# Gate and dispatch as one streaming stage, and output rows finished in slot order inside the experts

**Profile.** One profiled execution on the slowest core, in us unless ns is written; L12 is line 12 of the kernel. 1 busy time (PEld: TensorE's weight loads), 2 busy tenths in 40 slices (PEclk: granted clock), 3 DMA queues, 4 the chain that ended last, 5 costly groups with the idle time before them and its releaser, 6 DMA issues. The chain is left out here.

```text
span 3617.6 us, 60841 instructions
## 1 busy us (share of the span) xinstructions
PE 2530.7 (70%) x8999; PEld 1688.8 (47%) x8999; DVE 2182.1 (60%) x10315; ACT 1911.8 (53%) x5026; POOL 1910.2 (53%) x1977
## 2 busy tenths in 40 slices
PE   6747777776767777767777677572079999999700
PEld 5623444343434344434434344462068888888600
DVE  6566666666666676666666675696434444444378
ACT  3555656565565666666655666561035444544444
POOL 3077777777777777777777777103700000000176
PEclk9967776777776776776667778655589999999955
DMA  6666665666666565656565554231222222221143
GB/s 193 175 180 171 172 172 165 175 170 171 174 165 179 166 180 165 177 154 165 153 162 156 155 142 107 71 89 50 81 82 65 65 71 71 65 65 59 36 131 121
DMA packets 429323, 476.07 MB, mean 132 GB/s; under 512 B 72836, under 2 KB 355006, under 8 KB 429080
## 3 DMA queue, kind: packets, MB, share of 16 engines
q0 software_dynamic: 95024, 260.48, 26.2%
q1 hardware_dynamic: 307075, 187.04, 17.8%
q10 hardware_dynamic: 26980, 26.23, 2.4%
HBM read 401.56 MB, written 77.24 MB: 132 GB/s over the span
## 5 line engine op out<-in xcount | busy, mean ns | idle before, releaser
L636 POOL DMA_INDIRECT gathered<-node_rows,chunk_src x1664 | 1590.5, 956 | 613.6 <-issue 461.8
L1025 PE MATMUL sums<-gathered,onehot 128*128 128x257 f32 x3328 | 1414.9, 551 | 478.1 <-DVE node_sums L878 202.6
L1025 PEld LDWEIGHTS sums<-gathered,onehot 128*128 128x128 f32 x3328 | 753.3, 261 | 957.2 <-issue 407.7
L955 ACT ACTIVATE onehot<-dist,prob,neg_prob 128x128 f32<-128x128 f32 x1664 | 805.8, 484 | 505.7 <-PE sums L1025 499.1
L878 DVE TENSOR_TENSOR node_sums<-sums,node_sums 128x257 f32 x1560 | 648.1, 415 | 65.4 <-DVE node_sums L878 34.5
L944 ACT ACTIVATE dist<-iota,neg_pos 128x128 f32<-128x128 f32 x1664 | 643.4, 387 | 8.2 <-issue 8.1
L1564 POOL DMA_DIRECT2D expert_out<-slot_y x64 | 45.6, 717 | 752.0 <-DVE slot_y L1535 727.8
L726 DVE CUSTOM_DVE_ANT_0 edge_rows<-edge_rows,we_attn 128x128 f32<-128x128 f32 x1568 | 433.0, 281 | 6.3 <-DMA edge_rows<-in_edge_attr 6.1
L1507 DVE TENSOR_TENSOR h_low<-h_raw,h_high 128x512 fp32r<-128x512 f32 x256 | 175.3, 690 | 426.2 <-ACT h_high L1480 426.2
L1477 ACT ACTIVATE h_raw<-exp_psH,b1s 128x512 f32<-128x512 f32 x256 | 176.5, 689 | 254.0 <-PE exp_psH L1430 228.4
L875 DVE SCALAR_TENSOR_TENSOR node_sums<-node_sums,factor,sums 128x257 f32 x104 | 50.1, 482 | 418.4 <-PE sums L1025 230.8
(11 more groups left out here) (224 smaller groups left out, 3178.4 us busy)
## 6 DMA issues: line engine op xcount, KB each, us to landing
edge_rows<-in_edge_attr SPq DMA_DIRECT2D x195, 512.0 KB
gathered<-node_rows,chunk_src POOLq DMA_INDIRECT x1664
expert_rows<-zeros SPq DMA_DIRECT2D x64, 256.0 KB
w_raw<-in_L_ffn_w SPq DMA_DIRECT2D x16, 1024.0 KB, 5.8
slot_rows<-expert_rows SPq DMA_DIRECT2D x32, 512.0 KB, 4.0
expert_out<-slot_y POOLq DMA_DIRECT2D x64, 256.0 KB, 2.8
gate_x<-in_x SPq DMA_DIRECT2D x97, 128.0 KB, 2.2
out<-out_row SPq DMA_DIRECT2D x97, 128.0 KB, 1.9
```

The lines of the kernel that those rows point to most:

```text
L636: pool.indirect_dma_start(rows[i][:, g, 0:W], None, D["table"][:, :], bass.IndirectOffsetOnAxis(idx[i][:, g:g + 1], 0)).then_inc(gathered[ ...
L955: nc.scalar.activation(onehot[:, g % RING, :], dist[:, g % RING, :], ACT.Relu, scale=neg_prob[i][:, g:g + 1], bias=prob[i][:, g:g + 1]).th ...
L1025: nc.tensor.matmul(sums[g % RING][:, 0:S], onehot[:, g % RING, :], rows[i][:, g, 0:S], start=True, stop=True).then_inc(step_summed, 1)
```

**Timings so far.**

| what | value |
|---|---|
| median of 3 runs (lowest to highest) | 3617.58 us (3614.93 to 3621.16) |
| profiled execution, its own time | 3619.29 us |
| its span in the trace | 3617.6 us |
| gate: start of its first VectorE instruction (L1182) | 2305.4 us |
| experts: starts of the first and last matmul of the first product (L1430) | 2644.8 and 3403.7 us |
| busy: PE, DVE, ACT, POOL | 70%, 60%, 53%, 53% of the span |
| L1290, 98 scatters of the dispatch | 96.5 us busy on POOL, 242.3 us idle before them |

**Task.**

```python
x = x + _L0_gnn_ref(_layernorm(x), edge_index, edge_attr_128, ...)     # 12500 nodes x 256, 200000 edges
x = x + _L0_ffn_ref(_layernorm(x)[None], gate_w, ...)[0]

def _L0_ffn_ref(h, gate_w, gate_b, w1, b1, w2, b2):                    # E = 8 experts, 256 -> 1024 -> 256
    C = max(1, math.ceil(CAPACITY_FACTOR * T / E))                     # 1.25 * 12500 / 8, rounded up
    logits = x @ gate_w + gate_b
    probs = jax.nn.softmax(logits, axis=-1)
    idx = jnp.argmax(probs, axis=-1)
    prb = jnp.take_along_axis(probs, idx[:, None], axis=1)[:, 0]
    one_hot = jax.nn.one_hot(idx, E)
    pos = (jnp.cumsum(one_hot, axis=0) * one_hot).sum(-1).astype(jnp.int32) - 1
    kept = pos < C
    buf = jnp.zeros((E, C, D)).at[idx, where(kept, pos, C)].set(x, mode='drop')
    hmid = jax.nn.relu(jnp.einsum('ecd,edf->ecf', buf, w1) + b1[:, None, :])
    ybuf = jnp.einsum('ecf,efd->ecd', hmid, w2) + b2[:, None, :]
    y_tok = ybuf[idx, minimum(pos, C - 1)] * (prb * kept)[:, None]
    return jnp.nan_to_num(y_tok, nan=0.0, posinf=10000.0, neginf=-10000.0)
```

**Modification.**

- `gate` and `dispatch` become `route`. It goes through the tiles in batches of 7, 14 (six times) and 7, in buffers `rows` in a ring of three batches. A tile's row (the new node row, then weight, mean, 1/deviation and node number) is transposed without normalisation; the gate's weights are centred and the logits multiplied by 1/deviation. The slots of a batch come out of a running count while the next batch is worked on, and its rows are then scattered to DRAM. The plain rows are also stored to the output.
- `experts` loads rows of 260 numbers into four buffers, normalises them on VectorE, weights the product on VectorE as it leaves PSUM (`scale_y`), does the tests for what isn't finite, adds the node's row, and scatters the finished rows to the output by node number. A buffer of rows is loaded anew once its finished rows are out.
- `combine` and the DRAM tensor of expert results are gone.

```diff
+def route(nc, z, x, gate_w, gate_b, T, D, acc, out):
+    NT, E, K, U, W, R = z.node_tiles, z.experts, z.k1, z.turn, z.row, z.slot_row
+    TR, XR, RR = 3, 4, 3
+    sizes = [U] + [2 * U] * ((NT - 2 * U) // (2 * U)) + [U]
+    assert sum(sizes) == NT and z.last_rows < P
+    firsts = [sum(sizes[0:b]) for b in range(len(sizes))]
+    NB = len(sizes)
+    WEIGHT, MEAN, RSTD, ID = range(z.dim, R)
...
+            def load(b):
+                full = sizes[b] - (b == last)
+                if b >= 2:
+                    sp.wait_ge(x1_ready, end(b - 2))
+                at = firsts[b] * P
+                sp.dma_start(xb[b % 2][:, 0:full, :], x[at:at + full * P, :].rearrange("(t p) n -> p t n", p=P))\
+                  .then_inc(x_loaded[b % 2], 16)
+                if b == last:
+                    sp.dma_start(xb[b % 2][0:z.last_rows, full, :], x[(NT - 1) * P:z.nodes, :]).then_inc(x_loaded[b % 2], 16)
+            def store(b):
+                full = sizes[b] - (b == last)
+                sp.wait_ge(x1_ready, end(b))
+                at = firsts[b] * P
+                sp.dma_start(out[at:at + full * P, :].rearrange("(t p) n -> p t n", p=P), rows[b % RR][:, 0:full, 0:z.dim])\
+                  .then_inc(stored[b % RR], 16)
...
+            load(0)
...
+            load(1)
+            for b in range(NB):
+                store(b)
+                if b + 2 < NB:
+                    load(b + 2)
...
+            def relu(b, u):
+                if u == 0 and b >= RR:
+                    act.wait_ge(stored[b % RR], 16 * (uses(b, RR) - 1))
+                    act.wait_ge(sent[b % RR], sent_by(b - RR))
+                nc.scalar.activation(rows[b % RR][:, u, 0:z.dim], acc[:, (firsts[b] + u) * W:(firsts[b] + u) * W + z.dim],
+                                     ACT.Relu, scale=inv[:, firsts[b] + u:firsts[b] + u + 1]).then_inc(relu_ready, 1)
+            def copy(g):
+                act.wait_ge(x1_turned, g + 1)
+                if g >= XR:
+                    act.wait_ge(l_ready, g - XR + 1)
+                nc.scalar.copy(xT[:, g % XR, :, :], psT[g % TR][:, 0:z.dim].rearrange("p (k q) -> p k q", k=K))\
+                         .then_inc(xT_ready, 1)
+            def deviations(b):
+                k = sizes[b]
+                act.wait_ge(mv_ready, end(b))
+                if b > 0:
+                    act.wait_ge(rstd_ready, b)
+                nc.scalar.activation(std[:, 0:k], rows[b % RR][:, 0:k, RSTD], ACT.Sqrt, bias=T["eps"][:, 0:1])\
+                         .then_inc(std_ready, 1)
+            def exps(b):
+                k = sizes[b]
+                act.wait_ge(shift_ready, b + 1)
+                if b > 0:
+                    act.wait_ge(routed, b)
+                nc.scalar.activation(exped[:, 0:k, :], shifted[:, 0:k, :], ACT.Exp).then_inc(exp_ready, 1)
             act.wait_ge(inv_ready, 1)
...
+            for u in range(sizes[0]):
+                relu(0, u)
+            for b in range(NB):
+                k = sizes[b]
+                more = sizes[b + 1] if b < last else 0
+                for u in range(max(k, more)):
+                    if u < k:
+                        copy(firsts[b] + u)
+                    if u < more:
+                        relu(b + 1, u)
+                    if u == k // 2 and b > 0:
+                        exps(b - 1)
+                deviations(b)
+            exps(last)
...
+            def add(b, u):
+                if u == 0:
+                    v.wait_ge(x_loaded[b % 2], 16 * uses(b, 2) + 16 * (b == last))
+                v.wait_ge(relu_ready, firsts[b] + u + 1)
+                row = rows[b % RR][:, u, 0:z.dim]
+                nc.vector.tensor_tensor(row, row, xb[b % 2][:, u, :], ALU.add).then_inc(x1_ready, 1)
...
+                v.wait_ge(std_ready, b + 1)
+                nc.vector.reciprocal(row[:, 0:k, RSTD], std[:, 0:k]).then_inc(rstd_ready, 1)
+                v.wait_ge(rstd_ready, b + 1)
+                v.wait_ge(l_ready, end(b))
+                link(nc.vector.tensor_tensor(lg, psL[b % 2][:, 0:k * E].rearrange("p (u e) -> p u e", e=E),
+                                             wide(row[:, 0:k, RSTD]), ALU.mult))
+                nc.vector.tensor_tensor(lg, lg, gb[:, 0:k, :], ALU.add).then_inc(lg_ready, 1)
+                v.wait_ge(lg_ready, b + 1)
+                link(nc.vector.tensor_reduce(best[:, 0:k], lg, AX.X, ALU.max))
...
+                nc.vector.tensor_tensor_scan(cum_all[:, 0:E * (k + 1)], keep[k][:].rearrange("p e u -> p (e u)"),
+                                             hot_all[:, 0:E * (k + 1)], 0.0, ALU.mult, ALU.add).then_inc(hot_ready, 1)
+                v.wait_ge(hot_ready, b + 1)
+                link(nc.vector.tensor_copy(carry[:], cum[:, :, k]))
+            def give_slots(b):
+                k, row = sizes[b], rows[b % RR]
+                hot, cum = hots(k)
+                v.wait_ge(exp_ready, b + 1)
+                nc.vector.tensor_reduce(total[:, 0:k], exped[:, 0:k, :], AX.X, ALU.add).then_inc(routed, 1)
+                v.wait_ge(counted, b + 1)
+                link(nc.vector.tensor_tensor(picked[:, :, 0:k], psC[:, 0:E * k].rearrange("p (e u) -> p e u", e=E),
+                                             hot[:, :, 1:k + 1], ALU.mult))
...
+                nc.vector.scalar_tensor_tensor(out=slot[b % RR][:, 0:k], in0=over[:, 0:k], scalar=1.0,
+                                               in1=slot_f[:, 0:k], op0=ALU.subtract, op1=ALU.add).then_inc(slot_ready, 1)
+                v.wait_ge(slot_ready, b + 1)
...
+            for b in range(NB):
+                k = sizes[b]
+                for u in range(k + 2):
+                    if u < k:
+                        add(b, u)
+                    if 0 < u <= k:
+                        statistics(b, u - 1)
+                    if u > 1:
+                        gather_statistics(b, u - 2)
+                    if b > 0 and u == k // 3:
+                        choose(b - 1)
+                    if b > 0 and u == k - 2:
+                        give_slots(b - 1)
+            choose(last)
+            give_slots(last)
...
+            def count(b):
+                k = sizes[b]
+                view = lambda t: t[:, 0:E * (k + 1)].rearrange("p (e u) -> p e u", e=E)
+                pe.wait_ge(hot_ready, b + 1)
+                if b > 0:
+                    pe.wait_ge(slot_ready, b)
+                at = psC[:, 0:E * k].rearrange("p (e u) -> p e u", e=E)
+                nc.tensor.matmul(at, tri[:], view(hot_all)[:, :, 1:k + 1], start=True, stop=False)
+                nc.tensor.matmul(at, T["ones"][:], view(cum_all)[:, :, 0:k], start=False, stop=True).then_inc(counted, 1)
...
+            for b in range(NB):
+                for u in range(sizes[b]):
+                    g = firsts[b] + u
+                    pe.wait_ge(x1_ready, g + 1)
+                    if g >= TR:
+                        pe.wait_ge(xT_ready, g - TR + 1)
                     for k in range(K):
+                        op = nc.tensor.transpose(psT[g % TR][:, k * P:(k + 1) * P],
+                                                 rows[b % RR][:, u, k * P:(k + 1) * P], T["ident"][:])
+                    op.then_inc(x1_turned, 1)
+                    if g == 0:
+                        pe.wait_ge(w_centred, K)
+                    if u > 0:
+                        product(b, u - 1)
+                    if b > 0 and u == sizes[b] // 2 + 1:
+                        count(b - 1)
+                product(b, sizes[b] - 1)
+            count(last)
...
+            for b in range(NB):
+                k, row = sizes[b], rows[b % RR]
+                if b >= RR:
+                    pool.wait_ge(sent[b % RR], sent_by(b - RR))
+                nc.gpsimd.iota(row[:, 0:k, ID].bitcast(I32), pattern=[[P, k]], base=firsts[b] * P,
+                               channel_multiplier=1).then_inc(id_ready, 1)
+                pool.wait_ge(id_ready, b + 1)
+                pool.wait_ge(slot_ready, b + 1)
+                for u in range(k):
+                    pool.indirect_dma_start(D["buf"][:, :], bass.IndirectOffsetOnAxis(slot[b % RR][:, u:u + 1], 0),
+                                            row[:, u, :], None, bounds_check=E * z.slots - 1, oob_is_err=False)\
+                        .then_inc(sent[b % RR], 16)
...
-                i2 = (i * NB + b) % 2
-                if not (first and i * NB + b < 2):
-                    sp.wait_ge(x_turned, (number(m, i, b) - 1) * K1)
-                sp.dma_start(xs[i2][:], D["buf"][ds(number(m, i, b) * z.block, z.block), :]
-                             .rearrange("(t p) n -> p t n", p=P)).then_inc(x_loaded[i2], 16)
+                if not (first and i == 0):
+                    sp.wait_ge(y_saved[b % 2], 16 * TB * (NB // 2 * (2 * m + i - 1) + b // 2 + 1))
+                sp.dma_start(xs[b][:], D["buf"][ds(number(m, i, b) * z.block, z.block), :]
+                             .rearrange("(t p) n -> p t n", p=P)).then_inc(x_loaded[b], 16)
...
```

(213 more changed lines are left out.)

300 lines of the change are left out of this document (92 added, 208 removed).

**Estimate beforehand.** Serial stages bounded the kernel before; the stream was to be bound by its ring's chain, the experts slowed by TensorE's waits. 3617.6 - 180 - 105 + 60 = 3392, rounded to 3390 us, range 3325 to 3465.

**Outcome.** New time over old: 0.9397, so faster.

The kernel took 3401.55 us (median of 4 runs, 3396.62 to 3403.11), against 3619.37 us for the kernel before on the same chip: a ratio of 0.9397, with a 95% interval of 0.9381 to 0.9414. The profiled execution has a span of 3401.3 us.

| stretch | before | after | difference |
|---|---|---|---|
| up to the gate's first VectorE instruction | 2305.4 | 2305.2 | -0.2 |
| from there to the first matmul of the experts | 339.4 | 275.2 | -64.2 |
| to the last matmul of the experts (2644.8 to 3414.4; 2580.4 to 3382.3) | 769.6 | 801.9 | +32.3 |
| to the end | 203.2 | 19.0 | -184.2 |
| span | 3617.6 | 3401.3 | -216.3 |

What follows compares the result with a forecast made beforehand.

Steps and rivals of the forecast that it cites:

- The combine goes: End of the kernel: the combine, some 195 us, goes; about 18 us remain behind the last block, minus 180 us.
- The stream saves 105 us: Gate and dispatch, about 315 us to the last row sent, become one stream of 210 us: minus 105 us.
- The ring: Stream: with three batches of row buffers, ScalarE stands before the next batch's relus until the batch three earlier is sent.
- the period: Stream: sending, landing and ScalarE's copies, exponentials and slots chain to near 29 us per batch of 14, instead of 20.
- The sending: Stream: sending the rows of one batch of 14 takes about 17 us.
- ScalarE's release to the first transfer: Stream: copies, exponentials and slots take some 10 us for every batch.
- the last issue to the release: Stream: landing of a batch's sent rows takes 2 us.
- The experts grow by 60 us: Experts: VectorE's added work and later weight splits make TensorE wait, plus 60 us.
- The added work: Experts: VectorE gains normalisation, tests, select and addition on four tiles at once, about 7 us in each block.
- The wait: Experts: TensorE waits about 8 us for every expert, as VectorE splits the next first weights at the block's end.
- the second weights: Experts: the next expert's second weights load later, behind the split of its first weights.
- The clock as the way to a slower kernel: Experts: waits take TensorE's clock towards 0.58; half of 32 blocks last some 20 us longer, near 3,700 us; slower 0.05.

**Why the prediction held, and which of its terms missed.**

The main cause of the result is that the combine, a stage of its own in which TensorE had nothing to do, went into time of VectorE that lay idle behind TensorE's matmuls. From the last expert matmul to the end it was 203.2 us before and is 19.0 us after. VectorE's work during the experts rose from 334.8 to 532.9 us, while they grew by only 32.3 us. With this part of the change alone (gate and dispatch serial as before) the kernel took 3467.3 us, 153 us less than before; the streamed gate and dispatch gave the other 66 us.

- **The combine goes: right.** The forecast took 180 us off, with 18 us left behind the last block. The trace shows 184.2 us, with 19.0 us left.
- **The stream saves 105 us: right in its mechanism, too large by 41 us.** Measured were 64.2 us. The ring was forecast: ScalarE, which works in order, stands in front of the next batch's relus until the batch three earlier is sent, and the copies behind it stand too. With the relus put behind the copies, the kernel took 3370.2 us instead of 3401.6, and the period of a batch fell from 31.9 to 23.3 us. But the period was put at 29 us, and 31.9 were measured, four times over: some 12 us of the 41. The sending was sized right, 17.2 us for a batch (forecast 17); ScalarE's release to the first transfer took 12.0 us (forecast 10), and the last issue to the release 2.6 us (forecast 2). A larger miss had no term at all: VectorE's first addition came behind a wait of 22.0 us, because the gate's centred weights wait for one semaphore that also counts the load of the bias. That load had doubled from 28 to 56 KB and went from 11.1 to 21.6 us. Loaded once per partition, it cut the wait to 6.0 us and brought the experts' first matmul 16.2 us forward. The 13 us that are left no run separates. The forecast had no term of its own for the start of the stream, and the first transfer was issued 49.6 us after the gate's first instruction.
- **The experts grow by 60 us: right in sign and place, too large by 28 us.** They grew by 32.3 us. The added work was sized about right: 6.2 us more for each of the 32 blocks (forecast 7). The wait was mis-sized: it was put at about 8 us for every expert, and TensorE waited 2.6 us on average at each of seven changes of expert, 18.0 us in all, for the split of the next first weights, where the forecast had put it. For the second weights, which the forecast named too, TensorE did not wait. Waits for the weighted product and the normalised rows came to 4.4 us together, and stretches at the lower clock cost some 6 us more; the last 3 to 4 us of the growth no row here explains. With the split moved ahead of the last addition, the experts took 782.9 us.
- **The clock as the way to a slower kernel: a small part of it happened.** It was said that waits could take TensorE's clock towards 0.58 for half of the blocks. The clock did drop, but behind only four of the seven waits for the split and only for some 3 to 4 us each time, and its mean in the experts stayed at 0.99.

The sum, 3392 us rounded to 3390, missed 3401.55 us by 12 us only because two errors, 41 us too much gain in the stream and 28 us too much loss in the experts, nearly cancel. That part is luck.

**What to carry to other kernels.**

A stage that runs alone behind the matmuls can go into them where the engine that it needs is idle there: compare its work, taken per block and over several tiles at once, with that engine's free time per block, and then look at what the engine must do last before TensorE goes on, because the order at that point can cost as much as the added work: here it was 19 of the 32 us by which the experts grew. In a ring of buffers, put the wait for the ring behind everything in that engine's stream that the ring's own release depends on. Look at the small loads at the head of a new stage, above all those that share a semaphore with data that is wanted first.

**What the hardware showed that was not expected.**

**A load of 56 KB that took longer than one of 1792 KB.** The broadcast bias took 21.6 us to land at 56 KB, 11.1 us at 28 KB in the kernel before, and 5.6 us at 4 KB. It came in pieces of 32 bytes: with 52 KB less of it, the start of the stream had 1664 fewer packets under 512 bytes (2144 to 480). A load of 1792 KB of node rows, in pieces of 1 KB, took 9.9 us. From 28 to 56 KB, each KB more cost about 0.38 us. The load of the kernel before, and a stretch of the kernel after in which little else than the bias was under way (the last two numbers are the busy share of the DMA engines and GB/s):

```profile
gate_bias<-in_L_ffn_gate_b SPq DMA_DIRECT2D x1, 28.0 KB, 11.1
```

```profile
2312.00:2322.00 10.00, 0.00 (x0) 0.00 (x0) 0.00 (x0) 0.00 (x0) 0.00 (x0) 0.50 0.05 3
```

The Trainium skill, in DMA: Bandwidth & Descriptors, section Why small descriptors are slow (HBM only), says that every DMA operation carries a fixed 32 bytes of descriptor metadata and that each packet has a fixed overhead; these times agree in direction, but none of these runs shows that this overhead is the whole cost. A rival stays open: a share of 0.05 is less than one of sixteen engines kept busy (0.06), so the pieces may have gone one after another, on one engine or in turns, where larger loads keep many engines busy at once (a share of 0.80 from 2306 to 2310 us, with the first node rows).

**A wait of 2.6 us can cost more than 2.6 us.** TensorE's timeline at one change of expert in the kernel after:

```profile
2777.40 0.40 PE L1488 MATMUL exp_psY<-h_high,w_low 128*128 128x512 f32 x1
2780.39 0.50 PE L1472 MATMUL exp_psH<-x_high,w_high 128*128 128x512 f32 x1 [2.59 <-DVE w_low L1570]
...
2781.66 0.46 PE L1472 MATMUL exp_psH<-x_high,w_low 128*128 128x512 f32 x1
2781.92 0.63 PE L1472 MATMUL exp_psH<-x_high,w_high 128*128 128x512 f32 x1
2782.35 0.63 PE L1472 MATMUL exp_psH<-x_low,w_high 128*128 128x512 f32 x1
...
2784.91 0.56 PE L1472 MATMUL exp_psH<-x_low,w_high 128*128 128x512 f32 x1
2785.30 0.39 PE L1472 MATMUL exp_psH<-x_high,w_low 128*128 128x512 f32 x1
```

After the wait the matmuls first start every 0.23 us, as before it; about 1.3 us later they start every 0.43 us, and at 2785.3 they are fast again. The granted clock was 0.78 of full speed from 2779 to 2784 us and 0.87 in the next 5 us, so part of the stretch ran at the lower of the two levels, 1.2 GHz instead of 2.4. The nine matmuls from 2781.66 to 2785.30 took 3.6 us instead of 9 x 0.23 = 2.1: some 1.6 us more.

This did not happen each time. Three changes of expert in a row, with the granted clock as the third number from the end:

```profile
2778.00:2786.00 8.00, 5.61 (x18) 4.45 (x19) 2.84 (x2) 3.06 (x5) 3.72 (x2) 0.79 0.44 131
2880.00:2888.00 8.00, 5.92 (x30) 4.96 (x31) 3.24 (x3) 3.90 (x7) 3.67 (x2) 1.00 0.55 180
2981.00:2989.00 8.00, 6.27 (x22) 5.01 (x23) 2.43 (x3) 2.77 (x5) 3.29 (x2) 0.79 0.44 135
```

Of the seven waits, those of 2.59, 2.72, 2.53 and 2.37 us had a stretch of slow matmuls behind them, and those of 2.40, 2.71 and 2.69 us had none, so the length of the wait alone did not decide it. Four times 1.6 us is some 6 us, beside the 22 us of waits that are new: 28 to 29 of the 32.3 us by which the experts grew. With the split moved, one such stretch was left, behind a wait of 1.75 us, and the mean clock of the experts read 1.00 instead of 0.99.
